# Second half of the attention heads: exponentials on ScalarE head by head, with the negated maximum as bias

## The chip, the cores and the metric

One core of one Trainium2 chip runs the whole program. The metric is the device time of one execution in microseconds; less is better. The kernel before took 471.52 us, the median of three runs (471.15 to 477.01).

## What is computed

Four decoder layers on x of 16 x 64 tokens by 128 features, each with a cross attention over a context of 16 x 64 tokens and a feed-forward part, every result scaled by a gate and added to x. The cross attentions of layer 1 and layer 2 are the two that the change touches. Both have 16 heads of 8 features; cut to what matters:

```
Q, K, V = projections of layernorm(x) and of the context, in 16 heads of 8
layer 1: scores = Q K^T * scale - slope[h] * (query_pos - key_pos)
         e = exp(scores - max(scores));  attn = e / (1 + sum(e))
layer 2: scores = rope(Q) rope(K)^T * scale;  attn = softmax(scores)
x = x + tanh(g) * (attn V) W_o^T
```

Each query sees the 64 keys of its own batch entry, so a tile of 128 queries (two batch entries) has scores of 128 x (16 heads x 64 keys) = 128 x 1024.

## The kernel before, in words

Both attentions run through one set of functions, `attend_tensor`, `attend_scalar`, `attend_vector` and `attend_pool`, one for each engine, called with `cross1` (layer 1, `biased`) and `cross2` (layer 2, `rope`). Each is a loop over steps s with a tile's stages set apart by fixed leads: in step s TensorE projects tile s, multiplies the scores of tile s-2 (`lead_s`), transposes the probabilities of tile s-3 (`lead_t`), multiplies them with the values and sums them for tile s-4 (`lead_pv`), and does the output projection of tile s-5 (`lead_out`). g is the tile counted through both attentions: 0 to 7 in the first, 8 to 15 in the second. The order of the work on each engine is that of these loops, written out by hand, with semaphores between the engines. SyncE's queue only loads inputs ahead of time and stores the result at the end.

The 16 heads of a tile are two halves of 8 heads, one PSUM bank each: 128 x 512 in bank 0 and in bank 1 (`S_BANK`). There is one such pair of banks, so the score matmuls L836 of a tile wait until the tile before has left both. For each half VectorE adds the position bias in place (L1004, first attention only), takes the maximum of each head (L1005, into `rowmax`, 8 columns a half), and subtracts it while writing from the bank to `probs` in SBUF (L1009), which raises `a_sub`. ScalarE then takes the exponential in place in `probs` (L968), which raises `a_exp`. `probs` has two buffers, tiles even and odd. TensorE transposes `probs` (L851), ScalarE copies the result to SBUF (L961), TensorE multiplies (L869, L874, L878), VectorE inverts the sums and multiplies with them (L1026, L1030), TensorE projects (L913), and VectorE adds to x (L990).

ScalarE's order in a step is: evacuate the projections of tile s-1 (L940, L941, L951), copy the transposed probabilities of tile s-3 (L961), the exponentials of tile s-2. VectorE's is: residual of an older tile, softmax of tile s-2, then inverse and product of tile s-4. GpSimd spreads the keys (L1069), which the score matmuls also need (`a_kbd`).

Around the end of the first attention the router of the next layer is mixed in: `router_tensor` transposes normalised rows (L1148) that VectorE writes (L1257); ScalarE's evacuations of it (L1197, L1200) stand behind the exponentials of the step. The first projections of the experts (`piece_tensor`) reuse banks 0 and 1 and wait for the last tile. In the second attention step 4 holds a late rotation of queries and keys (L1723 on TensorE, L1726 on VectorE). After it, `tail_tensor` starts the feed-forward part of layer 2 and waits for the last tile too.

Elsewhere ScalarE already has eight exponentials head by head: in the product-key layer (L747), 128 x 32 each, from a bank, with a pointer to a column as scale.

Of the kernel before, what the change touches and what calls it, by code (L numbers as in the profile page):

```python
# [19 lines left out]
ACT = mybir.ActivationFunctionType  # L20
ALU = mybir.AluOpType
AX = mybir.AxisListType

P = 128
BATCH, SEQ, DIM = 16, 64, 128
TOKENS = BATCH * SEQ
TILES = TOKENS // P
HEADS, HEAD_DIM = 16, 8
HALF = 512
# [48 lines left out]
def build(nc, d_x, d_ctx, d_ctxt, d_pack, d_gates, d_qpos, d_kpos, d_mask, d_keep, d_out):  # L78
    ctx = ExitStack()
    with ctx:  # L80
# [6 lines left out]
        bank = [ctx.enter_context(nc.psum_tensor(f"bank{i}", [P, HALF], F32)) for i in range(8)]  # L87
# [16 lines left out]
        PB = sb("probs", 2 * HEADS * SEQ)  # L104
# [9 lines left out]
        rowmax = sb("rowmax", HEADS)  # L114
# [664 lines left out]
        a_kbd, a_s, a_max, a_sub, a_exp = sem("a_kbd"), sem("a_s"), sem("a_max"), sem("a_sub"), sem("a_exp")  # L779
# [21 lines left out]
        S_BANK, PT_BANK, O_BANK, PJ_BANK, Y_BANK = (0, 1), (2, 3), 4, (5, 6), 7  # L801
# [11 lines left out]
        def attend_tensor(pe, A):  # L813
            for s in range(A.n + lead_out + 1):
# [3 lines left out]
                if 0 <= i < A.n:  # L818
                    g = A.first + i
                    if A.rope:  # L820
                        pe.wait_ge(rope_q, i // 4 + 1)
                        if i == 0:
                            pe.wait_ge(m_sub, 2 * BATCH)
                    else:
                        pe.wait_ge(a_q, g + 1)
                    pe.wait_ge(a_kbd, g + 1)
                    q0 = P * (g % RING_Q)
                    if g > 0:
                        pe.wait_ge(a_sub, 2 * g - 1)
                    if g > 0:  # L830
                        pe.wait_ge(a_sub, 2 * g)
                    for b in range(2):
                        for half in range(2):

                            rows = slice(SEQ * half, SEQ * half + SEQ)
                            ins = pe.matmul(bank[S_BANK[half]][SEQ * b:SEQ * b + SEQ, :],  # L836
                                            A.queries[rows, q0 + SEQ * b:q0 + SEQ * b + SEQ],
                                            A.keys[rows, i, b].rearrange("p h k -> p (h k)"),
                                            start=True, stop=True)
                            if b == 1:  # L840
                                ins.then_inc(a_s, 1)
                i = s - lead_t
                if 0 <= i < A.n:
                    g = A.first + i
                    for half in range(2):
# [3 lines left out]
                        for j in range(4):  # L849
                            at = 1024 * (g % 2) + HALF * half + P * j  # L850
                            ins = pe.transpose(bank[PT_BANK[half]][:, P * j:P * j + P], PB[:, at:at + P], ident)  # L851
# [4 lines left out]
                if 0 <= i < A.n:  # L856
                    g = A.first + i
# [8 lines left out]
                    for b in range(2):  # L866
                        for j in (0, 2, 4, 6, 1, 3, 5, 7):
                            at = 1024 * (g % 2) + P * j + SEQ * b
# [7 lines left out]
                    for j in (0, 2, 4, 6, 1, 3, 5, 7):  # L876
                        at = 1024 * (g % 2) + P * j
# [53 lines left out]
        def attend_scalar(a, A):  # L931
            for s in range(FIRST_BATCH if A.biased else A.n + lead_t + 1):
                i = s - 1
                if 0 <= i < A.n:
                    g = A.first + i
                    a.wait_ge(a_proj, g + 1)
                    pj, q0 = bank[PJ_BANK[g % 2]], P * (g % RING_Q)
                    if not A.rope:
                        if i >= AHEAD:
                            a.copy(KT[:, q0:q0 + P], pj[:, 0:P]).then_inc(a_k, 1)  # L940
                        a.mul(QT[:, q0:q0 + P], pj[:, P:2 * P], SCALE8).then_inc(a_q, 1)  # L941
                    if g >= RING_V:
                        a.wait_ge(a_pv, g - RING_V + 1)
                    for half in range(2):


                        rows = slice(SEQ * half, SEQ * half + SEQ)
                        src = pj[rows, 2 * P:4 * P].rearrange("p (m j c d) -> p m j c d", m=PAIRS_H, j=2, c=2)
                        dst = VMu[rows, g % RING_V].rearrange("p b j c -> p (b j c)")\
                            .rearrange("p (m x c d) -> p m x c d", m=PAIRS_H, x=4, c=2)  # L950
                        ins = a.copy(dst[:, :, 0:4:3, half, :], src[:, :, :, half, :])  # L951
                    ins.then_inc(a_v, 1)
                i = s - lead_t
                if 0 <= i < A.n:
                    g = A.first + i
                    for half in range(2):
                        a.wait_ge(a_t, 2 * g + half + 1)
                        if g >= 2:
                            a.wait_ge(a_pv, g - 1)
                        at = 1024 * (g % 2) + HALF * half  # L960
                        a.copy(PTB[:, at:at + HALF], bank[PT_BANK[half]][:, :]).then_inc(a_pt[half], 1)  # L961
                i = s - lead_s
                if 0 <= i < A.n:
                    g = A.first + i
                    for half in range(2):
                        a.wait_ge(a_sub, 2 * g + half + 1)
                        at = 1024 * (g % 2) + HALF * half
                        a.activation(PB[:, at:at + HALF], PB[:, at:at + HALF], ACT.Exp).then_inc(a_exp, 1)  # L968
                if A.biased and s == 2:
                    out_bias_scalar(a)  # L970
                    next_normalise_scalar(a, 1)
                elif A.biased and s == 3:
                    next_turn_scalar(a, 1)
                if A.rope and s == 3:
                    half_turned(a, 1, 7)
                if A.rope and s == 10:
                    turned_scalar(a, F_NORM, 0, 5)
                if A.biased:
                    router_scalar(a, s, EARLY)
                    router_scalar(a, s, LATE)  # L980
                    for n in first_pieces.get(s, ()):
                        piece_scalar(a, n)

        def attend_vector(v, o, A):
            for s in range(lead_s, A.n + lead_out + 2):
# [7 lines left out]
                if 0 <= i < A.n:  # L993
                    g = A.first + i
                    parts = []
                    for half in range(2):
                        at = 1024 * (g % 2) + HALF * half
                        parts.append((PB[:, at:at + HALF].rearrange("p (h k) -> p h k", h=8),
                                      bank[S_BANK[half]][:, :].rearrange("p (h k) -> p h k", h=8),
                                      rowmax[:, 8 * half:8 * half + 8]))  # L1000
                    for half, (probs, scores, m) in enumerate(parts):
                        v.wait_ge(a_s, 2 * g + half + 1)
                        if A.biased:
                            o.link(v.tensor_tensor(scores, scores, bias1[:, i, 8 * half:8 * half + 8, :], ALU.add))  # L1004
                        v.tensor_reduce(m, scores, AX.X, ALU.max).then_inc(a_max, 1)  # L1005
                        if g >= 2 and half == 0:
                            v.wait_ge(a_t, 2 * (g - 1))
                        v.wait_ge(a_max, 2 * g + half + 1)
                        v.tensor_tensor(probs, scores, m[:, :, None].to_broadcast([P, 8, SEQ]),  # L1009
                                        ALU.subtract).then_inc(a_sub, 1)  # L1010
                if A.rope and s == 2:
# [338 lines left out]
        def piece_tensor(pe, n):  # L1350
            q, kind, i = pieces[n]
            if n < 2:
                pe.wait_ge(a_sub, 2 * TILES)
            elif pieces[n - 2][1] == "q":
                pe.wait_ge(m_qd, pieces[n - 2][2] // 2 + 1)
            else:
                pe.wait_ge(m_ev, ev_count(n - 1))
            if n == 2 * PAIRS_H:
                wait_evacuated(pe, 0, 6)
                wait_evacuated(pe, 1, 4)  # L1360
            if n % QUARTER_PIECES == 0:
                pe.wait_ge(r_ht, nth(min(q, 2), 1, 1, 3))
            out = bank[piece_bank(n)]
            if kind == "V":
                at = SEQ * (4 * q + i)
                for rh in range(2):
                    ins = pe.matmul(out[SEQ * rh:SEQ * rh + SEQ, :], HT[:, at:at + SEQ], W("e_v", HALF * rh, HALF),  # L1367
                                    start=True, stop=True)
            else:
                ins = pe.matmul(out[:, 0:2 * P], W("e_k" if kind == "K" else "e_q", P * i, P),  # L1370
                                HT[:, 2 * P * q:2 * P * q + 2 * P], start=True, stop=True)
            ins.then_inc(m_pj, 1)
# [962 lines left out]
                pe.matmul(bank[k][:, :], ident, W("e_q", 0, HALF), start=True, stop=True)  # L2335

        def tail_tensor(pe):
            pe.wait_ge(a_sub, 4 * TILES)
            unit_tensor(pe, 0)
            for r in range(UNITS):  # L2340
                if r + 1 < UNITS:
# [368 lines left out]
```

## Time and profile before

| what | value |
|---|---|
| median of three runs | 471.52 us |
| the profiled execution's own time | 471.33 us |
| its span | 469.5 us |
| busy share TensorE matmul / VectorE / ScalarE / GpSimd | 85% / 78% / 47% / 38% |
| first attention, score matmuls | 78.8 to about 121.5 us |
| second attention, score matmuls | 304.1 to about 337.6 us |
| mean granted clock of TensorE | 0.953 |

The profile is one execution; its times count from the span's start. A line such as "L836" is a line of the kernel. In a timeline row, "[0.88 <-DVE probs L1009]" says that the engine sat idle for 0.88 us before the instruction and what released it; "x8" merges eight instructions, and the second number is then the time from the first one's start to the last one's end. PE is TensorE's matmul, PEld its weight load, DVE VectorE, ACT ScalarE, POOL GpSimd. A granted clock of 1.00 is 2.4 GHz, one of 0.50 is 1.2 GHz.

### The profile page before, as it was taken

How to read it: one execution, taken by the hardware profiler on the slowest of the kernel's cores; microseconds unless marked ns; L12 is line 12 of the kernel's file. 1: busy time of each engine (PE TensorE's matmuls, PEld its weight loads, DVE VectorE, ACT ScalarE, POOL GpSimd, SP SyncE). 2: the span in 40 equal slices, each digit the busy share in tenths (PEclk: the TensorE clock that was granted, in tenths of full speed). 3: DMA queues.
4: the chain of work that ended last, by engine and by line, in shares of the span. 5: the costliest groups of instructions: out<-in, count | busy, mean ns of one | idle time of the engine just before them, and what ended most of it. 6: DMA issues, size and time to landing. Idle time of an engine off the chain costs nothing. (4 is left out here: it accounts for less than half of the span.)

```text
span 469.5 us, 11084 instructions
## 1 busy us (share of the span) xinstructions
PE 401.1 (85%) x4306; PEld 270.4 (58%) x4312; DVE 364.9 (78%) x1106; ACT 219.2 (47%) x492; POOL 178.3 (38%) x185
## 2 busy tenths in 40 slices
PE   3885989798898798889998977869968998999896
PEld 2534866465565356656665665535645555665564
DVE  5798995799862869798889599779986987848563
ACT  1268863755324455464555243155534323744622
POOL 4202767334012348648777554656011301002010
PEclk9998899999768999999999799989999999999799
DMA  8900000000000000000000000000100000000000
GB/s 315 420 7 1 1 2 2 0 3 2 1 1 0 1 2 3 1 2 3 1 1 3 1 5 1 0 1 3 47 1 1 1 2 0 1 0 2 0 24 22
DMA packets 5063, 10.44 MB, mean 22 GB/s; under 512 B 530, under 2 KB 3730, under 8 KB 4628
## 3 DMA queue, kind: packets, MB, share of 16 engines
q1 hardware_dynamic: 5012, 9.74, 5.4%
q8 instruction: 34, 0.56, 0.5%
q14 instruction: 17, 0.14, 0.1%
HBM read 9.21 MB, written 0.52 MB: 21 GB/s over the span
## 5 line engine op out<-in xcount | busy, mean ns | idle before, releaser
L1370 PE MATMUL bank<-HT,pack 128*128 128x256 f32 x128 | 41.5, 440 | 10.4 <-ACT KBD L1383 8.1
L1419 POOL TENSOR_TENSOR scratch<-scratch,probs 128x512 f32<-128x512 f32 x28 | 35.3, 1270 | 17.4 <-ACT scratch L1392 17.3
L1370 PEld LDWEIGHTS bank<-HT,pack 128*128 128x128 f32 x128 | 22.4, 208 | 20.2 <-ACT KBD L1383 13.1
L968 ACT ACTIVATE probs<-probs 128x512 f32<-128x512 f32 x32 | 20.2, 631 | 24.2 <-DVE probs L1009 24.1
L1489 DVE TENSOR_TENSOR probsT<-bank,probs 128x512 f32<-128x512 f32 x32 | 20.5, 682 | 9.8 <-PE bank L1586 9.8
L1653 POOL TENSOR_TENSOR KT<-KT,KBD 128x512 f32<-128x512 f32 x16 | 16.7, 1042 | 27.0 <-DVE KBD L1478 26.6
L1462 DVE TENSOR_REDUCE rowmax<-bank 128x8 f32<-128x512 f32 x32 | 21.8, 680 | 5.8 <-PE bank L1540 5.6
L1629 ACT COPY probsT<-bank 128x512 f32<-128x512 f32 x32 | 18.7, 585 | 14.4 <-PE bank L1566 14.3
L1846 POOL TENSOR_SCALAR var_eps<-mean_var 128x4 f32<-128x4 f32 x6 | 1.7, 285 | 62.3 <-DVE mean_var L1836 62.3
L1005 DVE TENSOR_REDUCE rowmax<-bank 128x8 f32<-128x512 f32 x32 | 22.0, 686 | 3.4 <-PE bank L836 2.9
L1387 ACT COPY scratch<-bank 128x512 f32<-128x512 f32 x16 | 9.3, 585 | 31.8 <-PE bank L1367 31.8
L1666 POOL TENSOR_TENSOR QT<-probsT 128x256 f32<-128x256 f32 x32 | 22.5, 725 | 3.7 <-DVE probsT L1489 3.7
L961 ACT COPY probsT<-bank 128x512 f32<-128x512 f32 x32 | 17.5, 588 | 13.8 <-PE bank L851 13.7
L1009 DVE TENSOR_TENSOR probs<-bank,rowmax 128x512 f32<-128x512 f32 x32 | 22.1, 692 | 2.1
L851 PEld LDWEIGHTS bank<-pack,probs 128*128 128x128 f32 x128 | 15.1, 151 | 13.9 <-ACT probs L968 9.8
L1540 PEld LDWEIGHTS bank<-KBD,scratch 64*64 64x64 f32 x1024 | 16.6, 135 | 11.1 <-issue 11.1
L1069 POOL TENSOR_TENSOR scratch<-KT,pack 128x1024 f32<-128x1024 f32 x8 | 15.2, 1908 | 19.5 <-ACT KT L940 19.5
L696 PE MATMUL bank<-pack,scratch 128*128 128x128 f32 x128 | 19.7, 301 | 1.8 <-POOL scratch L767 1.7
L1955 PEld LDWEIGHTS bank<-pack,VM 128*128 128x128 f32 x144 | 18.7, 192 | 4.1 <-issue 2.6
L1586 PE MATMUL bank<-probsT,scratch 64*64 64x128 f32 x512 | 19.0, 284 | 1.7 <-ACT probsT L1629 1.6
L696 PEld LDWEIGHTS bank<-pack,scratch 128*128 128x128 f32 x128 | 17.5, 208 | 4.8 <-issue 3.7
L1843 POOL TENSOR_SCALAR var_eps<-mean_var 128x4 f32<-128x4 f32 x2 | 0.4, 193 | 51.5 <-DVE mean_var L1836 51.5
(378 smaller groups left out, 1112.0 us busy)
## 6 DMA issues: line engine op xcount, KB each, us to landing
pack<-in_pack SPq DMA_DIRECT2D x1, 2048.0 KB, 12.9
pack<-in_pack SPq DMA_DIRECT2D x1, 1736.0 KB, 17.5
pack<-in_pack SPq DMA_DIRECT2D x1, 1163.5 KB, 8.5
pack<-in_pack SPq DMA_DIRECT2D x1, 576.5 KB, 5.2
X<-in_x SPq DMA_DIRECT2D x1, 512.0 KB, 4.2
ctxT<-in_ctxt SPq DMA_DIRECT2D x1, 512.0 KB
pack<-in_pack SPq DMA_DIRECT2D x1, 512.0 KB, 13.5
QT<-in_ctx SPq DMA_DIRECT2D x1, 512.0 KB
```

The source lines that it names most:

```text
L696: ins = pe.matmul(out, pw[:, t % 2, h].rearrange("p i k -> p (i k)"), ident, start=(h == 0), stop=(h == PK_HEADS - 1))
L968: a.activation(PB[:, at:at + HALF], PB[:, at:at + HALF], ACT.Exp).then_inc(a_exp, 1)
L1005: v.tensor_reduce(m, scores, AX.X, ALU.max).then_inc(a_max, 1)
L1009: v.tensor_tensor(probs, scores, m[:, :, None].to_broadcast([P, 8, SEQ]), ALU.subtract).then_inc(a_sub, 1)
L1370: ins = pe.matmul(out[:, 0:2 * P], W("e_k" if kind == "K" else "e_q", P * i, P), HT[:, 2 * P * q:2 * P * q + 2 * P], start=True, stop=True)
L1419: g.tensor_tensor(qx[:, q % 2, i].rearrange("p b (s k) -> p b s k", s=2), qs[q_count(n) % 2].rearrange("p (b k) -> p b k", b=4)[:, :, None ...
L1462: o.link(v.tensor_reduce(m, scores, AX.X, ALU.max))
L1489: v.tensor_tensor(pair_o[rh].rearrange("p (h s k) -> p h s k", h=4, s=2), bank[3 + rh][:, :].rearrange("p (h s k) -> p h s k", h=4, s=2), ...
L1586: ins = pe.matmul(bank[3 + rh][SEQ * (i % 2):SEQ * (i % 2) + SEQ, at:at + P], vq[rows, q % 2, r, SEQ * (4 * hh + i):SEQ * (4 * hh + i) + SEQ],
L1629: a.copy(pair_pt[u % 2], bank[2][:, :]).then_inc(m_ptc, 1)
L1666: g.tensor_tensor(slots_summed(b - 1, rh), both[:, :, 0], both[:, :, 1], ALU.add)\
L1955: ins = pe.matmul(bank[ACC_BANK][:, P * i:P * i + P], act_t[r % 3][:, P * i:P * i + P], W("f_w2", P * e, P), start=(e == 0 and i == 0), st ...
```

## The change

For the second half of the heads (bank 1) VectorE no longer subtracts. It takes the maximum with its sign turned, which now raises `a_sub`, and ScalarE computes the exponential of each of the 8 heads by an instruction of its own, 128 x 64, read from the score bank and written to `probs`, with the head's column of `rowmax` as bias. Only the last of the eight raises `a_exp`. The first half stays as it was. What reuses the score banks (the next tile's scores, the experts' first projections, the layer behind the second attention) waits for `a_exp` in place of `a_sub`.

```diff
 attend_tensor
                     if g > 0:
                         pe.wait_ge(a_sub, 2 * g - 1)
                     if g > 0:
-                        pe.wait_ge(a_sub, 2 * g)
+                        pe.wait_ge(a_exp, 2 * g)
 attend_scalar
                     for half in range(2):
                         a.wait_ge(a_sub, 2 * g + half + 1)
                         at = 1024 * (g % 2) + HALF * half
-                        a.activation(PB[:, at:at + HALF], PB[:, at:at + HALF], ACT.Exp).then_inc(a_exp, 1)
+                        if half == 0:
+                            a.activation(PB[:, at:at + HALF], PB[:, at:at + HALF], ACT.Exp).then_inc(a_exp, 1)
+                        else:
+                            for h in range(8):
+                                ins = a.activation(PB[:, at + SEQ * h:at + SEQ * h + SEQ],
+                                                   bank[S_BANK[1]][:, SEQ * h:SEQ * h + SEQ], ACT.Exp,
+                                                   bias=rowmax[:, 8 + h:9 + h])
+                            ins.then_inc(a_exp, 1)
 attend_vector
+                        if half == 1:
+                            v.tensor_reduce(m, scores, AX.X, ALU.max, negate=True).then_inc(a_sub, 1)
+                            continue
                         v.tensor_reduce(m, scores, AX.X, ALU.max).then_inc(a_max, 1)
                         if g >= 2 and half == 0:
                             v.wait_ge(a_t, 2 * (g - 1))
-                        v.wait_ge(a_max, 2 * g + half + 1)
+                        v.wait_ge(a_max, g + 1)
                         v.tensor_tensor(probs, scores, m[:, :, None].to_broadcast([P, 8, SEQ]),
                                         ALU.subtract).then_inc(a_sub, 1)
 piece_tensor
-                pe.wait_ge(a_sub, 2 * TILES)
+                pe.wait_ge(a_exp, 2 * TILES)
 tail_tensor
-            pe.wait_ge(a_sub, 4 * TILES)
+            pe.wait_ge(a_exp, 4 * TILES)
```

## Rows read from the trace of the kernel before

**Rows 1.** The page, busy time of each engine over the span.

```profile
PE 401.1 (85%) x4306; PEld 270.4 (58%) x4312; DVE 364.9 (78%) x1106; ACT 219.2 (47%) x492; POOL 178.3 (38%) x185
```

**Rows 2.** Waits in the first attention, 78 to 126 us: engine line waited for, us, times, longest.

```profile
PE bank L836 <- DVE probs L1009: 3.7, 6, 1.5
```

**Rows 3.** Timeline, first attention, tile 1 to tile 2: start, us, engine, line, [idle before].

```profile
84.34 1.09 PE L836 MATMUL bank<-scratch,QT 64*64 64x512 f32 x8 [0.88 <-DVE probs L1009]
...
85.47 0.70 DVE L1004 TENSOR_TENSOR bank<-bank,KBD 128x512 f32<-128x512 f32 x1 [1.28 <-PE bank L836]
...
88.26 0.69 DVE L1005 TENSOR_REDUCE rowmax<-bank 128x8 f32<-128x512 f32 x1
...
88.99 0.69 DVE L1009 TENSOR_TENSOR probs<-bank,rowmax 128x512 f32<-128x512 f32 x1
...
89.71 0.63 ACT L968 ACTIVATE probs<-probs 128x512 f32<-128x512 f32 x1 [0.67 <-DVE probs L1009]
...
89.83 1.09 PE L836 MATMUL bank<-scratch,QT 64*64 64x512 f32 x8 [1.52 <-DVE probs L1009]
```

**Rows 4.** ScalarE's timeline: exponentials head by head, and a bias pointer at 512 columns.

```profile
25.32 2.55 ACT L716 ACTIVATE scratch<-bank,pack 128x512 f32<-128x512 f32 x4
...
45.28 1.51 ACT L747 ACTIVATE scratch<-bank,small 128x32 f32<-128x32 f32 x8
...
46.63 1.19 ACT L1089 ACTIVATE KBD<-QT 128x512 f32<-128x512 f32 x2
```

**Rows 5.** ScalarE's groups by form: busy us, mean ns of one, idle before.

```profile
L1383 ACT ACTIVATE KBD<-bank,pack 128x256 f32<-128x256 f32 x32 | 14.6, 472 | 8.3 <-PE bank L1370 8.3
...
L747 ACT ACTIVATE scratch<-bank,small 128x32 f32<-128x32 f32 x64 | 12.4, 323 | 0.6
...
L716 ACT ACTIVATE scratch<-bank,pack 128x512 f32<-128x512 f32 x4 | 2.5, 687 | 0.0
```

**Rows 6.** Timeline, first attention, from the scores of tile 6 to its end.

```profile
112.19 1.09 PE L836 MATMUL bank<-scratch,QT 64*64 64x512 f32 x8 [0.30 <-DVE probs L1009]
...
118.24 0.59 DVE L1257 TENSOR_SCALAR H<-X,mean_var,rstd 128x128 f32<-128x128 f32 x2
...
118.98 0.66 PE L1148 MATMUL bank<-pack,H 128*128 128x128 f32 x2 [2.69 <-DVE H L1257]
...
119.57 1.98 PE L836 MATMUL bank<-scratch,QT 64*64 64x512 f32 x8
...
121.61 0.70 DVE L1004 TENSOR_TENSOR bank<-bank,KBD 128x512 f32<-128x512 f32 x1 [1.33 <-PE bank L836]
...
125.92 0.63 ACT L968 ACTIVATE probs<-probs 128x512 f32<-128x512 f32 x1 [1.31 <-DVE probs L1009]
```

**Rows 7.** Windows: length, busy of PE, PEld, DVE, ACT, POOL, granted clock, DMA.

```profile
118.00:125.00 7.00, 6.02 (x52) 3.50 (x52) 5.46 (x11) 2.70 (x5) 0.00 (x0) 0.51 0.01 2
...
131.50:142.00 10.50, 10.50 (x75) 7.54 (x75) 5.79 (x28) 2.60 (x7) 0.93 (x2) 0.51 0.01 2
```

**Rows 8.** Timeline, second attention, score matmuls of tiles 1 to 7 and what releases them.

```profile
307.88 0.69 DVE L1009 TENSOR_TENSOR probs<-bank,rowmax 128x512 f32<-128x512 f32 x1
...
309.30 1.99 PE L836 MATMUL bank<-KBD,scratch 64*64 64x512 f32 x8 [3.48 <-POOL KBD L1069]
...
314.28 1.09 PE L836 MATMUL bank<-KBD,scratch 64*64 64x512 f32 x8
...
318.87 1.12 PE L1723 MATMUL bank<-HT,pack 128*128 128x512 f32 x2
...
319.93 1.09 PE L836 MATMUL bank<-KBD,scratch 64*64 64x512 f32 x8
...
324.05 1.09 PE L836 MATMUL bank<-KBD,scratch 64*64 64x512 f32 x8
...
327.35 0.69 DVE L1009 TENSOR_TENSOR probs<-bank,rowmax 128x512 f32<-128x512 f32 x1
...
336.52 1.09 PE L836 MATMUL bank<-KBD,scratch 64*64 64x512 f32 x8 [0.61 <-DVE probs L1009]
```

## The prediction

> **What bounds the kernel now.** I read four views, from coarse to fine. The page first: TensorE's matmuls are busy for 85% of the span and VectorE for 78%, ScalarE for 47% [rows 1]. These are averages over many stages; the change touches two of them, the first attention (scores of its eight tiles from 78.8 to 120.7 us) and the second (304 to 338 us). In the waits of the first attention there is one line that matters: the score matmuls L836 waited six times for the subtraction L1009, and for nothing that ScalarE does [rows 2]. The timeline shows how tight that ring is. From the scores of tile 1 at 84.34 to those of tile 2 at 89.83 are 5.49 us: the scores take 1.13 us until VectorE may start (85.47), VectorE does add, maximum and subtraction for the first bank and the same for the second, the last subtraction ends at 89.68, and the next scores start 0.15 us later [rows 3]. So here a tile costs what one round costs, whatever TensorE does in between: 1.13 + 4.21 + 0.15. Through the change the release of the score banks moves from VectorE's subtraction to ScalarE's exponentials, so the whole question is how long the part from the second maximum to the release of the bank is, before and after.
>
> **Part 1, the subtraction goes.** Sixteen subtractions of 0.69 us leave VectorE (one per tile; the first bank keeps its own). In the round that saves the step from the maximum at 88.26 to the subtraction at 88.99, then the subtraction and its hand-over: from the end of the second maximum (88.95) to the next scores (89.83) are 0.88 us today [rows 3]. The maximum is now negated. No row shows a negated one; whole-bank operations of VectorE take 0.70 (add), 0.69 (maximum) and 0.69 (subtraction) whatever they compute [rows 3], so I put its extra cost at 0, with 0.01 us a tile on either side. The wait a_max of the first bank changes only its number.
>
> **Part 2, eight exponentials for one.** Today's exponential of a half takes 0.63 us [rows 3]. The new ones are eight instructions of 128x64 from the bank, each with a pointer for its bias. The nearest rows are the eight exponentials head by head of the product-key layer, 128x32 from a bank with a pointer for the scale. One of them lasts 323 ns on average [rows 5], but they overlap: from the first at 45.28 to the next instruction at 46.63 are 1.35 us for eight, 0.169 us from start to start [rows 4]. A column costs (687 - 472) / 256 = 0.84 ns [rows 5], 32 columns more 0.027 us. That gives 0.196 us from start to start and some 0.33 us for the last: 7 x 0.196 + 0.33 = 1.70 us. Bounds: below, 64 columns can't be quicker than 32, so 7 x 0.169 + 0.32 = 1.50 us. Above, the four activations with a bias pointer at 512 columns take 2.55 us [rows 4], so (2.55 - 0.687) / 3 = 0.621 us from start to start; less 448 columns that is 0.245, and the eight take 7 x 0.245 + 0.33 = 2.05 us. Far above, without any overlap, 8 x 0.33 = 2.64 us. I take 1.70, because the row that it comes from differs only in 32 columns and in which operand is the pointer.
>
> The Trainium skill prices this form (ScalarE: Activation LUTs, section on what ACT_TABLE_LOAD costs): about 280 ns plus 0.833 ns a column with a bias pointer, successive ones overlapping by about 93 ns. For 64 columns that is 333 ns each and 240 ns from start to start, 2.01 us for eight: an estimate by that page. The trace agrees on one instruction's length and not on the overlap at 32 columns, where the page's formula gives 214 ns and the row 169. By the page the total would come out near the rival A below.
>
> **Part 3, the round.** The scores of the next tile now wait for the last exponential. From the end of the second maximum: 0.03 us to ScalarE (89.68 to 89.71 is today's [rows 3]), 1.70 us, and a hand-over to TensorE between those 0.03 and VectorE's 0.15, I take 0.09. That is 1.82 us against 0.88: +0.94 us a round. A round of the first attention becomes 4.61 (84.34 to 88.95) + 1.82 = 6.43 us. ScalarE is free for it: its exponential of the first half is over before the second maximum, its copies stand before that, and VectorE's reciprocal and product now fall into the exponentials, so they delay nothing. Behind the waiting score matmul in TensorE's queue stand transposes (they wait for the same exponentials anyway), values, sums, projections and the output of older tiles, about 4 us that fit into the round; they only move with it.
>
> **Part 4, the first attention.** Tile 0 to 1: +0.94. Tiles 1 to 6 took 112.19 - 84.34 = 27.85 us for five rounds, because the later ones also carried VectorE's reciprocal, product and residual; now 5 x 6.43 = 32.15, +4.30. Tile 6 to 7 is another case: 119.57 - 112.19 = 7.38 us, since the router's transpose L1148 stands ahead of the scores and waited 2.69 us for VectorE's L1257, which follows the softmax of tile 6 [rows 6]. With the new round L1257 starts at 4.61 + 0.03 us after the scores and L1148 0.74 us behind it (118.24 to 118.98), so it is done by 6.0 us and hidden behind the exponentials: the step is 6.43, -0.95. Sum so far +4.29. In that 2.69 us gap the granted clock fell from 2.4 to 1.2 GHz (0.51 over 118 to 125) and stayed there until about 125 [rows 7]; tile 7's add started 2.04 us after its scores (121.61) where 1.13 is normal [rows 6]. The new gap is some 1.3 us, then L1148, then 0.4 us; the gap of 1.52 us ahead of 89.83 cost no clock [rows 3]. I expect the clock to stay: -0.91. Tile 7's own last exponential comes 4.94 us after its add today (125.92 + 0.63 - 121.61), and 4.61 - 1.13 + 0.03 + 1.70 = 5.21 then, +0.27; its copies and the router behind it follow in ScalarE's order. First attention: 4.29 - 0.91 + 0.27 = +3.65, of which I take +3.3, since behind the old exponential ScalarE waited about half a microsecond for TensorE anyway.
>
> **Part 5, the second attention.** No addition of a bias here. Tile 1's scores wait for GpSimd's keys (L1069) at 309.30, while tile 0's second subtraction started at 307.88 [rows 8]; the new exponentials end at about 307.85 + 1.82 = 309.7, +0.4. Tile 1 to 2: +0.94, so +1.3. Tile 2 to 3 is set by the rotation L1723 (318.87), which waits for VectorE's product behind the softmax: that comes 0.7 us earlier relative to the tile, ends at about 320.6, and the exponentials end at 320.7: +0.8. Tiles 3 to 7 took 4.12 and then (336.52 - 324.05) / 3 = 4.16 us; the new round is 3.27 (second maximum ends where the subtraction starts, 327.35 - 324.05 less 0.03) + 1.82 = 5.09: +0.97 and 3 x 0.93. Tile 7 starts +4.6. What follows it in the chain, statistics, norm and router of the next layer, stands behind the softmax in VectorE's list and gets 0.7 back: +3.9.
>
> **Sum.** 3.3 + 3.9 = +7.2 us. The profiled execution took 471.33 us (span 469.5, 1.8 around it), 0.2 below the median of 471.52, so I make the sum against it: 478.5 us, 1.5% slower. What would not show: 11 us less VectorE work, since VectorE is idle while the ring waits for ScalarE.
>
> **Rivals.** A: the pointer costs what it costs at 512 columns. Eight exponentials are then 2.05 us, +0.35 for each of some 15 rounds (8 and 7): +5.3 us, 484 us, slower by 2.6%. For it speaks the bias pointer in that row (the scale pointer of the 32-column row may be cheaper); against it that the 32-column row is the nearer shape. It is also where the page quoted above leads. B: no overlap, 2.64 us: 15 x 0.94 = +14 us, 492.6 us; the 1.35 us for eight speak against it. C, the other side: the clock. It is at the lower of its two levels, 1.2 GHz, from about 118.3 to 125 and again for 10.5 us from 131.5 [rows 7]. If the calmer end of the first attention kept both stretches at full rate, and all their time were TensorE's, half of 17 us, 8.5 us, would come back: 478.5 + 0.9 (already counted) - 8.5 = 470.9 us, just not slower. It decides only if over 8 of these 8.5 us are real; against it, VectorE and ScalarE work in those stretches at their own pace, and TensorE's idle time grows by about 1 us a round, which could as well cost clock (+1 to +2 us, 480).
>
> **Chances.** Forecast (474.5 to 480.9): 0.66. A 0.25, B 0.04, C 0.05. The range reaches from the lower bound of the exponentials (15 x 0.2 = 3.0 less, 475.5) with a little clock to A with a little more: 474.5 to 485. A measurement of this kernel can tell about 2% from no change, so bounds are 462.1 and 481.0: faster 0.01, within 0.69, slower 0.30.
>
> **What would show it.** Right: the score matmuls wait for ScalarE's new line, rounds of about 6.4 us (5.5 to 5.6 before) in the first and 5.1 us (4.16) in the second attention, eight exponentials in about 1.7 us, L836 of tile 7 at 1.09 us and not 1.98. Wrong: rounds unchanged (the exponentials are hidden somewhere), 7 us and more (rival A or B), or half the clock for long stretches of either attention.

## The result, and the profile after

The changed kernel takes 484.61 us, the median of four runs (483.94 to 485.05); the kernel before took 474.26 us in the four runs beside it (471.15 to 477.07). The ratio is 1.022 with a 95% interval of 1.013 to 1.031. It is slower, as forecast, but 6 us above the forecast of 478.5, and the interval lies on both sides of the 2% within which the forecast put it with 0.69. The time is inside the stated range (474.5 to 485) by 0.4 us only, and outside the band of the forecast itself (474.5 to 480.9): the upper end of the range was taken from rival A, whose cost was not what came. That it fell inside is in part luck. The four runs before lie in two pairs (471.15 and 471.52, 477.01 and 477.07), and ratios here leave out runs more than 1.5% above the fastest of their kernel. Against the 471.33 us that the forecast was added to, the change is +13.3 us where +7.2 was forecast. The two profiled executions took 485.05 and 471.33 us, with spans of 483.3 and 469.5: 13.8 us apart. Those two traces are compared here. (Lines move: L1004, L1005 and L1009 of before are L1011, L1015 and L1019 after; the negated maximum is L1013, the eight exponentials L972, the first half's L969.)

The waits of the first attention in the kernel after (78 to 132 us; engine line waited for, us, times, longest):

```profile
DVE bank L1011 <- PE bank L836: 16.1, 8, 3.1
...
PE bank L836 <- ACT probs L972: 10.9, 7, 2.8
```

The wait for the subtraction [rows 2] has become a wait for the eight exponentials, and VectorE, which used to be the busy member of the ring, now idles in it. Before, its wait for the scores was (78 to 126 us):

```profile
DVE bank L1004 <- PE bank L836: 5.8, 4, 2.0
```

The timeline of one round of the first attention after, tile 4 to tile 5:

```profile
105.19 1.09 PE L836 MATMUL bank<-scratch,QT 64*64 64x512 f32 x8 [1.27 <-ACT probs L972]
...
106.32 0.70 DVE L1011 TENSOR_TENSOR bank<-bank,KBD 128x512 f32<-128x512 f32 x1 [1.61 <-PE bank L836]
...
108.57 0.63 ACT L969 ACTIVATE probs<-probs 128x512 f32<-128x512 f32 x1 [0.60 <-DVE probs L1019]
...
109.18 0.69 DVE L1013 TENSOR_REDUCE rowmax<-bank 128x8 f32<-128x512 f32 x1
...
109.91 1.75 ACT L972 ACTIVATE probs<-bank,rowmax 128x64 f32<-128x64 f32 x8 [0.70 <-DVE rowmax L1013]
...
111.80 1.09 PE L836 MATMUL bank<-scratch,QT 64*64 64x512 f32 x8 [1.28 <-ACT probs L972]
```

This answers to [rows 3]: the add starts 1.13 us behind the scores, the second maximum ends at 109.87, the eight last from 109.91 to 111.66, the next scores start 0.14 us later. A round is 6.61 us (forecast 6.43; before 5.49 to 5.63). All seven steps of the first attention are 6.5 to 6.6 us, also the one to tile 7. The groups by form, with the mean in ns:

```profile
L972 ACT ACTIVATE probs<-bank,rowmax 128x64 f32<-128x64 f32 x128 | 28.0, 330 | 5.6 <-DVE rowmax L1013 5.6
```

One exponential of 128x64 lasts 330 ns, as forecast, and eight take 1.75 us: (1.75 - 0.33) / 7 = 0.203 us from start to start, where I had put 0.196 from [rows 4, 5]. The negated maximum costs 0.69 us like the plain one.

The second attention after, the odd step, tile 1 to 2, and one ordinary round:

```profile
314.52 1.98 PE L836 MATMUL bank<-KBD,scratch 64*64 64x512 f32 x8 [4.02 <-ACT probs L972]
...
316.55 0.69 DVE L1015 TENSOR_REDUCE rowmax<-bank 128x8 f32<-128x512 f32 x1 [1.81 <-PE bank L836]
...
317.34 0.69 DVE L1019 TENSOR_TENSOR probs<-bank,rowmax 128x512 f32<-128x512 f32 x1
...
318.44 0.59 ACT L961 COPY probsT<-bank 128x512 f32<-128x512 f32 x1 [0.27 <-PE bank L851]
...
318.92 0.63 ACT L969 ACTIVATE probs<-probs 128x512 f32<-128x512 f32 x1
...
319.45 1.74 ACT L972 ACTIVATE probs<-bank,rowmax 128x64 f32<-128x64 f32 x8
...
321.34 1.09 PE L836 MATMUL bank<-KBD,scratch 64*64 64x512 f32 x8 [1.29 <-ACT probs L972]
...
332.06 1.09 PE L836 MATMUL bank<-KBD,scratch 64*64 64x512 f32 x8 [1.01 <-ACT probs L972]
...
337.20 1.09 PE L836 MATMUL bank<-KBD,scratch 64*64 64x512 f32 x8 [1.00 <-ACT probs L972]
```

The ordinary round is 5.14 us (forecast 5.09, before 4.16 [rows 8]). Tile 1 to 2 took 6.82 us against 4.98: VectorE was done with the first subtraction at 318.03, but ScalarE stood at the copies of the transposes, late because TensorE ran at 1.2 GHz, and the eight, ready to go at 318.63, began at 319.45.

Where the 13.8 us lie, by the starts of the score matmuls in both traces:

| stretch | before | after | difference | forecast |
|---|---|---|---|---|
| first attention, tile 0 to 7 | 40.79 | 46.22 | +5.4 | +4.3 |
| tile 7 to the second attention | 184.57 | 183.80 | -0.8 | -1.0 |
| second attention, tile 0 to 7 | 32.38 | 38.67 | +6.3 | +4.6 |
| from there to the end of the span | 132.98 | 135.81 | +2.8 | -0.7 |
| sum (first start +0.0) | | | +13.8 | +7.2 |

### The profile page after: what moved, and what is told of

The parts are those of the page before. It is cut to its first block and busy times, and to the rows that moved or that the text cites. A ratio compares the mean times of both kernels' runs of the same rounds, so it can differ in the third digit from the quotient of the medians.

```text
span 483.3 us, 11186 instructions
## 1 busy us (share of the span) xinstructions
PE 405.5 (84%) x4312; PEld 273.6 (57%) x4312; DVE 355.7 (74%) x1090; ACT 235.9 (49%) x604; POOL 178.6 (37%) x185
## 5 line engine op out<-in xcount | busy, mean ns | idle before, releaser
L972 ACT ACTIVATE probs<-bank,rowmax 128x64 f32<-128x64 f32 x128 | 28.0, 330 | 5.6 <-DVE rowmax L1013 5.6
L1472 DVE TENSOR_REDUCE rowmax<-bank 128x8 f32<-128x512 f32 x32 | 21.8, 680 | 6.7 <-PE bank L1550 6.6
L1011 DVE TENSOR_TENSOR bank<-bank,KBD 128x512 f32<-128x512 f32 x16 | 11.1, 695 | 16.1 <-PE bank L836 16.1
L851 PE MATMUL bank<-pack,probs 128*128 128x128 f32 x128 | 19.4, 296 | 1.4 <-ACT probs L972 1.4
L1015 DVE TENSOR_REDUCE rowmax<-bank 128x8 f32<-128x512 f32 x16 | 11.0, 690 | 12.4 <-PE bank L836 12.1
```

What stands on the lines that cost most here:

```text
L972: ins = a.activation(PB[:, at + SEQ * h:at + SEQ * h + SEQ], bank[S_BANK[1]][:, SEQ * h:SEQ * h + SEQ], ACT.Exp, bias=rowmax[:, 8 + h:9 + h])
L1472: o.link(v.tensor_reduce(m, scores, AX.X, ALU.max))
```

## The experiments

Theory R, the ring: the time comes from the score banks being released by the last of eight exponentials. Rival W: it comes from ScalarE's longer work as such. Rival C: a large part is TensorE's clock. Ratios are to the kernel before, run beside each on the same chip.

**Half of the change.** `first_only` and `second_only` keep the old form in the other attention:

```diff
-                        if half == 0:
+                        if half == 0 or not A.eight:
...
-                        if half == 1:
+                        if half == 1 and A.eight:
```

> The change in the first attention alone; the second as before. Ring theory (a round lasts until ScalarE's last exponential releases the bank): rounds of 6.6 us in the first attention, 4.15 in the second, the score matmul of tile 7 of the first about 5.5 us later than before, the total about 4 to 5 us above the kernel before. If the clock or the later stages made the 13.8 us, this run adds less than 2 or more than 8.

> The change in the second attention alone. Ring theory: rounds of 5.15 us there, and with the first attention's own share (4 us) the two parts should add up to the whole: about 8 to 9 us above the kernel before. Of these, 5 to 6 are rounds; 1 to 3 more come behind it (the normalisation queued behind VectorE's reciprocal of tile 6, and TensorE at 1.2 GHz after the longer gap). If the parts don't add up, the second attention's extra hangs on where the first one ends.

Measured: first_only 476.94 us, ratio 1.012 (1.004 to 1.021); second_only 479.71 us, 1.018 (1.011 to 1.025). Rounds of 6.60 to 6.61 us in the first attention (one of 7.43, with its scores at 1.2 GHz) and 4.12 to 4.16 in the second, and the other way round 5.48 to 5.63 and 5.14. The medians are 5.4 and 8.2 us above the 471.56 beside them, 13.5 us together, near the 13.8 us between the two profiled executions (by the spans of their own profiled executions the parts are 4.1 and 7.8 us). In second_only the tile 1 to 2 step of the second attention is again 6.82 us: it doesn't hang on the first attention. The steady rounds of each part fell where the ring theory put them.

**The eight without holding the bank.** `sub_kept_eight` is the kernel before, with these lines for the second half's exponential:

```diff
+                            for h in range(8):
+                                head = PB[:, at + SEQ * h:at + SEQ * h + SEQ]
+                                ins = a.activation(head, head, ACT.Exp, scale=W("ones", 0, 1))
+                            ins.then_inc(a_exp, 1)
```

> Subtraction and its release of the bank as before; only ScalarE's exponential of the second half is cut into eight (128x64, in place in SBUF, with a pointer to a column of ones as scale). ScalarE then does as much as in the changed kernel. Ring theory: rounds as before (5.5 and 4.15 us), since the eight no longer hold the bank: within 2 us of the kernel before. Rival (ScalarE's longer work itself is what costs): rounds of 6 us and more and 8 us or more in total.

Measured: 478.17 us, ratio 1.013 (1.007 to 1.020): more than the 2 us expected. Its timeline, first attention:

```profile
95.93 1.09 PE L836 MATMUL bank<-scratch,QT 64*64 64x512 f32 x8
...
101.27 0.95 DVE L1032 RECIPROCAL inverse<-bank 128x128 f32<-128x128 f32 x1
...
101.38 2.02 ACT L973 ACTIVATE probs<-probs,pack 128x64 f32<-128x64 f32 x8 [1.28 <-DVE probs L1015]
...
101.59 1.09 PE L836 MATMUL bank<-scratch,QT 64*64 64x512 f32 x8
```

The scores start 0.21 us into the eight, and the round is 5.66 us, 0.1 more than before, though the eight now take 2.02 us. In the second attention the steady rounds are 4.10 to 4.16 us, but for one of 4.55, and the step from tile 1 to 2 is 5.74 us (4.98 before). So ScalarE's work as such hardly lengthens a round; rival W falls for the rounds. It does not fall for the whole time: 6.6 us, half of what the change costs, are there although the banks are released as before. Tile 7 of the first attention starts at 119.96, 0.4 us later than before, 4.3 us more come between there and the second attention, 1.1 in it and 1.2 behind it. At the end of the first attention ScalarE's longer work does hold TensorE, ahead of the second half of tile 7's transposes, where the kernel before had no gap:

```profile
127.48 0.66 PE L851 MATMUL bank<-pack,probs 128*128 128x128 f32 x4 [1.98 <-ACT probs L973]
```

The windows of sub_kept_eight and then of the kernel before (busy of the five engines, then the granted clock, DMA share, GB/s):

```profile
128.00:142.00 14.00, 13.78 (x129) 10.24 (x128) 8.73 (x39) 2.90 (x9) 2.78 (x6) 0.51 0.01 1
148.00:163.00 15.00, 12.44 (x96) 6.95 (x98) 8.86 (x40) 2.51 (x8) 5.43 (x6) 0.54 0.01 2
```

```profile
128.00:142.00 14.00, 13.25 (x131) 9.45 (x131) 8.54 (x38) 3.90 (x10) 2.79 (x6) 0.63 0.00 1
148.00:163.00 15.00, 11.46 (x106) 5.78 (x106) 10.09 (x41) 5.35 (x12) 5.07 (x5) 0.89 0.00 1
```

Where before had 0.63 and 0.89 it has 0.51 and 0.54, both stretches at 1.2 GHz almost throughout. Matmul by matmul, this kernel falls behind the kernel before by 1.0 us between 128 and 133 us, by 1.7 us between 150 and 163 and by 2.6 us between 205 and 210.5, each time while its clock is at 1.2 GHz and the other's is not, and it gets 0.9 us back from 260 to 280. So the 4.3 us are lost at the lower clock. That the gap of 1.98 us is what brought the clock down is not shown.

**One instruction in place of eight.** `one_exp` is the changed kernel with

```diff
-                            for h in range(8):
-                                ins = a.activation(PB[:, at + SEQ * h:at + SEQ * h + SEQ],
-                                                   bank[S_BANK[1]][:, SEQ * h:SEQ * h + SEQ], ACT.Exp,
-                                                   bias=rowmax[:, 8 + h:9 + h])
+                            a.activation(PB[:, at:at + HALF], bank[S_BANK[1]][:, :], ACT.Exp,
+                                         bias=minus_half[:, 0:1], scale=1e-3).then_inc(a_exp, 1)
```

> The changed kernel, but the second half's exponential is one instruction of 128x512 from the bank with a pointer as bias (a constant column, scale 0.001, so the values of that half are not the reference's). It leaves out the head's own maximum as bias and seven instructions. Ring theory: 0.69 us in place of 1.75 between the maximum and the release, rounds 1.05 us shorter than the changed kernel's: 5.5 us in the first attention and 4.1 in the second, total within 2 us of the kernel before. Rival (the hand-over to ScalarE or the read from the bank costs, not the number of instructions): rounds stay at 6 us and more.

Measured: 465.59 us, ratio 0.987 (0.982 to 0.993). The timeline of its first attention:

```profile
93.33 0.69 DVE L1010 TENSOR_REDUCE rowmax<-bank 128x8 f32<-128x512 f32 x1
...
94.06 0.69 ACT L971 ACTIVATE probs<-bank,minus_half 128x512 f32<-128x512 f32 x1 [0.70 <-DVE rowmax L1010]
...
94.89 1.09 PE L836 MATMUL bank<-scratch,QT 64*64 64x512 f32 x8 [0.44 <-ACT probs L971]
```

Rounds of 5.48 to 5.56 and 4.07 to 4.12 us. Same release by ScalarE, same hand-overs, one instruction of 0.69 us in place of 1.75: the round is 1.06 us shorter than the changed kernel's. So a round loses by the number of instructions in the ring, and not because ScalarE releases the bank. The total was expected within 2 us of the kernel before and came out 6 us below it: a miss. Of the 20.6 us between its span (462.7) and the changed kernel's, 13.4 lie in the two attentions; the rest lies outside them, with a mean clock of 0.963 against 0.943. This kernel leaves out each head's own maximum in the second half, so it is no version to use.

**Giving each bank its own wait.** `split_waits` on the changed kernel, `split_before` on the kernel before (there with `a_sub` for both):

```diff
-                    if g > 0:
-                        pe.wait_ge(a_sub, 2 * g - 1)
-                    if g > 0:
-                        pe.wait_ge(a_exp, 2 * g)
-                    for b in range(2):
-                        for half in range(2):
+                    for half in range(2):
+                        if g > 0:
+                            pe.wait_ge(a_sub if half == 0 else a_exp, 2 * g - 1 + half)
+                        for b in range(2):
```

> The changed kernel, but the score matmuls go bank by bank, and each bank has its own wait: bank 0 for VectorE's subtraction, bank 1 for the eight exponentials. Then the next tile's first half is multiplied, and VectorE works on it, while ScalarE is at the eight. Ring theory: rounds of 5.4 to 5.7 us in the first attention and 4.1 to 4.4 in the second, so 8 us or more come back: 470 to 476 us. If the eight cost by their place on ScalarE and not by holding the banks, the time stays near the changed kernel's 484.

> The kernel before with the same order of the score matmuls, bank by bank, each behind its own subtraction. Control: what the order alone does. VectorE works 5 to 5.5 us of a round there already, so at most 0.2 us a round is to be had: 468 to 473 us. If it gains as much as split_waits does over the changed kernel, the order is worth it by itself and says nothing on the eight exponentials.

Measured: split_waits 477.49 us, ratio 1.012 (1.003 to 1.022), so 7 us of the changed kernel's time came back where at least 8 was expected. The first attention's steady rounds fell to 5.26 us. split_before 468.72 us, 0.994 (0.989 to 0.998): the order alone is worth 0.6%. The gain on the changed kernel is larger, so the joint wait cost it more than it cost the kernel before. But the second attention's rounds stayed near 5.0 us, not 4.1 to 4.4: a miss. Its timeline in split_waits shows why not less:

```profile
332.09 0.64 ACT L967 ACTIVATE probs<-probs 128x512 f32<-128x512 f32 x1
...
332.62 1.75 ACT L970 ACTIVATE probs<-bank,rowmax 128x64 f32<-128x64 f32 x8
```

The subtraction that the first waits for had ended at 331.10; ScalarE was at the two copies L959 until 332.2. A second ring had taken over: last exponential, scores of bank 1, transposes, copies, exponentials.

**Moving the copies behind the exponentials** on ScalarE, the whole block of the transposes' copies, `split_reorder` with split and `reorder_only` with joint waits:

```diff
-                i = s - lead_t
-                if 0 <= i < A.n:
...
-                        a.copy(PTB[:, at:at + HALF], bank[PT_BANK[half]][:, :]).then_inc(a_pt[half], 1)
                 i = s - lead_s
                 if 0 <= i < A.n:
...
                             ins.then_inc(a_exp, 1)
+                i = s - lead_t
+                if 0 <= i < A.n:
...
+                        a.copy(PTB[:, at:at + HALF], bank[PT_BANK[half]][:, :]).then_inc(a_pt[half], 1)
```

> Split waits, and ScalarE takes the exponentials of tile s-2 ahead of the copies of the transposed probabilities of tile s-3. Queue theory: in split_waits the second attention's rounds stayed at 5.0 us because the first half's exponential stood behind those two copies (1.07 us), which wait for transposes, which wait for the scores behind the last eight. With the copies moved behind, rounds of the second attention fall to 4.1 to 4.4 us, 4 us or more of the total come back over split_waits: 469 to 473 us. Rival (VectorE or TensorE hold the split round at 5.0): rounds stay at 5.0.

> The changed kernel with the same move on ScalarE and joint waits. Ring theory: its rounds wait for the eight exponentials from the second maximum on, and the copies lie ahead of that, so rounds stay at 6.6 and 5.15 us. Only tile 1 to 2 of the second attention (6.82 us, where late copies held up the exponentials) should fall to about 6. Total 482 to 485 us, against 484.6. If it falls by 4 us or more, the place of the copies was a main cause.

Measured: split_reorder 478.64 us, ratio 1.012 (1.002 to 1.022); reorder_only 488.27 us, 1.035 (1.023 to 1.046). The first is a miss: rounds of the second attention, by the starts of the second maximum, are 4.10, 5.05, 4.11 and 4.50 us, so every other round did fall to 4.1, but the total didn't move against split_waits. What holds the longer ones stays open. In reorder_only the rounds stayed at 6.61 and 5.20 us, as the ring theory says, and tile 1 to 2 fell by 0.7 us (6.10 against 6.82). The total, 482 to 485 us by the expectation, still rose by 3.7 us. In its profiled execution 1.2 us are lost before the first attention starts, where its code is the same, 0.8 in it (one round of 7.39 us with its scores at 1.2 GHz) and 2.9 between tile 7 and the second attention; 0.5 come back in that one and 1.7 behind it. At the end of the first attention the copies now stand behind 0.63 + 1.75 = 2.4 us of exponentials with no steady round to hide them; that this is the reason for the 2.9 us is argued and not shown. So the place of the copies was no main cause, and gained nothing by the move.

**One maximum for eight heads, one exponential.** `joint_second` takes it in the second attention, where softmax allows it, for both halves; `joint_split` adds the split waits:

```diff
+                        if A.rope:
+                            v.tensor_reduce(rowmax[:, 8 * half:8 * half + 1], bank[S_BANK[half]][:, :], AX.X,
+                                            ALU.max, negate=True).then_inc(a_sub, 1)
+                            continue
...
+                            a.activation(PB[:, at:at + HALF], bank[S_BANK[half]][:, :], ACT.Exp,
+                                         bias=rowmax[:, 8 * half:8 * half + 1]).then_inc(a_exp, 1)
```

> The kernel before, but in the second attention both halves take one maximum over their 512 scores and one exponential of 128x512 from the bank with it as bias (softmax doesn't depend on which number is subtracted). No subtraction there, no eight instructions. Ring theory: from the second maximum to the release 0.03 + 0.69 + 0.14 us, as long as with the subtraction, and 0.7 us less in the first half, so TensorE's own work bounds the round at 4.07 us: 468 to 471 us, at or a little below the kernel before.

> joint_second with the score matmuls bank by bank, each bank with its own wait: both gains together. Split_before took 0.6% off the kernel before. Ring theory: the first attention as in split_before (mean round 5.3 us), the second bound by TensorE at 4.07 us: 466 to 470 us, below the kernel before and the changed one.

Measured: joint_second 472.32 us, ratio 0.996 (0.992 to 1.001); its ordinary rounds are 4.09 to 4.12 us, with no idle time of TensorE ahead of their scores. joint_split 470.62 us, ratio 1.002 (0.997 to 1.007). Both are level with the kernel before, and both medians lie above what was expected (468 to 471 and 466 to 470 us): there TensorE bounds the round, and 0.05 us a round is all that was left. Of the kernels that do the whole computation, split_before is the only one whose interval lies below the kernel before.

**The clock.** `fill_tail` and `fill_first` add two matmuls that nothing reads to the changed kernel, the one ahead of L1870 behind the second attention, the other ahead of L1158 in the step to tile 7:

```diff
+                    for _ in range(2):
+                        pe.matmul(bank[5][:, :], ident, W("rows", 0, HALF), start=True, stop=True)
                     four_turn(pe, F_NORM, h_half(0), 5)
```

> The changed kernel plus two matmuls of 128x512 whose result nothing reads, into bank 5 behind the second attention, in the gap of 1.33 us that TensorE has ahead of L1870. Clock theory: behind that gap the granted clock fell to 1.2 GHz from about 357 to 364 us and the first expert matmuls came 1.5 us late; with the gap filled it stays at 2.4 GHz there and 1 to 2 us come back (483 us). Rival (the lateness behind the second attention is a wait for VectorE and ScalarE): no change, or 0.3 us slower.

> The changed kernel plus two such matmuls into bank 5 ahead of the router's transpose L1158, in the gap of 1.24 us of the first attention's step to tile 7. Clock theory: the scores of tile 7 take 1.09 us and not 1.98, the add starts 1.13 us after them and not 2.03, and 1 to 2 us come back (483 us). Rival: the clock falls all the same, since the gap of 0.86 us ahead of the scores stays, and the time doesn't change.

Measured: fill_tail 484.75 us, ratio 1.027 (1.022 to 1.032); fill_first 485.69 us, 1.029 (1.024 to 1.034). No change in the medians against the changed kernel's 484.61, and yet each did its work on the spot. The changed kernel, end of the first attention and behind the second, then fill_first and fill_tail at those places:

```profile
124.00:129.00 5.00, 4.14 (x46) 2.23 (x48) 2.84 (x6) 2.02 (x8) 0.00 (x0) 0.66 0.00 0
357.00:364.00 7.00, 7.00 (x64) 5.09 (x64) 3.85 (x17) 2.37 (x4) 0.00 (x0) 0.51 0.00 0
```

```profile
124.00:129.00 5.00, 4.43 (x71) 2.56 (x70) 3.74 (x7) 2.81 (x10) 0.00 (x0) 1.00 0.01 3
149.00:163.00 14.00, 11.77 (x94) 6.74 (x96) 7.87 (x38) 2.42 (x6) 4.43 (x6) 0.52 0.01 2
```

```profile
356.00:363.00 7.00, 5.57 (x70) 3.49 (x68) 5.09 (x24) 2.72 (x4) 0.00 (x0) 1.00 0.00 0
```

In fill_first the clock stays at 2.4 GHz at tile 7, its scores take 1.09 us and the add follows 1.13 us behind. But 20 us later it is at 1.2 GHz for almost all of 14 us. In fill_tail the stretch behind the second attention is at 2.4 GHz, and the first expert matmul L1936 (L1938 there) starts 12.6 us behind the scores of tile 7 and not 14.0 (359.70 - 347.14 against 361.46 - 347.49). In the kernel before it is 12.4 us (348.96 - 336.52). So the clock cost 1.4 us there. Between tile 7 and 148 us fill_first's profiled execution gained 2.3 us on the changed kernel's, and it lost 2.8 us by 162, in the stretch at 1.2 GHz. For fill_tail the total can't tell: its four runs lie 4 us apart (481.78 to 485.79). The expectation was right on the spot and wrong on the total.

## Why the prediction was right or wrong

**The ring** was right, and its sizes nearly so: the eight at 1.75 us (1.70), the second attention's round at 5.14 (5.09). The first attention's round is 0.18 us above the forecast: 0.05 in the eight, 0.05 in the hand-over to TensorE (0.14, where I took 0.09), 0.07 ahead of the second maximum (2.86 us from the add's start against 2.79). Over the five rounds and the step to tile 7 that is the +1.1 of the table. one_exp and sub_kept_eight show the mechanism from both sides, for the rounds. The sum as a whole was too small by 6.6 us of the 13.8, all misses to one side: 1.1 in the first attention, 0.2 behind it, 1.7 in the second and 3.5 from there on.

**"I expect the clock to stay"** (part 4) failed. The step to tile 7 became 6.61 us, and L1158 was hidden, as forecast:

```profile
123.75 0.41 PE L1158 MATMUL bank<-pack,H 128*128 128x128 f32 x2 [1.24 <-DVE H L1267]
...
125.02 1.98 PE L836 MATMUL bank<-scratch,QT 64*64 64x512 f32 x8 [0.86 <-ACT probs L972]
...
127.05 0.70 DVE L1011 TENSOR_TENSOR bank<-bank,KBD 128x512 f32<-128x512 f32 x1 [1.99 <-PE bank L836]
```

The gaps were as small as forecast (1.24 and 0.86 us), and the clock fell all the same: 1.98 us as in [rows 6]. From [rows 3] I had concluded that a gap of 1.5 us costs nothing; it doesn't follow. The length of a gap alone didn't tell in either direction: the gap ahead of tile 2's scores was longer and cost no clock in the changed kernel, and in fill_first, with the same code up to there, the clock fell at the gap ahead of tile 1's scores, which cost none in the changed kernel (85.43). The first row is the changed kernel's, the second fill_first's.

```profile
91.97 1.09 PE L836 MATMUL bank<-scratch,QT 64*64 64x512 f32 x8 [2.76 <-ACT probs L972]
```

```profile
84.77 1.99 PE L836 MATMUL bank<-scratch,QT 64*64 64x512 f32 x8 [1.93 <-ACT probs L972]
```

So the rows gave "I expect the clock to stay" too little ground. That the stretch from tile 7 to the second attention came out at -0.8 (forecast -1.0) is then no confirmation: the -0.9 of the clock isn't in it, and other things, among them shorter slow stretches there (124 to 129, 138 to 146 and 152 to 156 us, against [rows 7]), made it up. Against them stands one stretch that the kernel before doesn't have, 206.8 to 210.2 us at 1.2 GHz, in which the changed kernel falls 1.6 us further behind.

**Part 5, tile 1 to 2** failed: +1.8 us where +0.9 was said. I had given the second attention's ScalarE queue no thought there; at 1.2 GHz the transposes are late, the copies hold ScalarE, and the first half's exponential and the eight stand behind them (shown in the timeline above; reorder_only takes 0.7 us of it away). The step from tile 2 to 3 failed too: it became 0.1 us shorter (5.56 against 5.65), not 0.5. The rotation L1733 starts 4.51 us behind the scores of tile 2 (325.85 - 321.34), where L1723 started 4.59 behind them before. In both traces it starts as the projection L809 ahead of it in TensorE's order ends (318.21 + 0.66, 325.26 + 0.66), with no gap, so TensorE's own queue set it and not VectorE's product, and what VectorE saves bought nothing. The four rounds from tile 3 to 7 came at +4.0 where +3.8 was said.

**"Gets 0.7 back"** (part 5) failed. VectorE's list indeed ran 0.7 us earlier, but then it waited:

```profile
352.54 0.66 PE L851 MATMUL bank<-pack,probs 128*128 128x128 f32 x4 [1.03 <-ACT probs L972]
...
354.28 0.96 DVE L1036 RECIPROCAL inverse<-bank 128x128 f32<-128x128 f32 x1 [0.88 <-PE bank L878]
...
355.97 1.00 PE L1870 MATMUL bank<-pack,H 128*128 128x128 f32 x4 [1.33 <-DVE H L1864]
...
361.46 1.91 PE L1936 MATMUL bank<-HT,pack 128*128 128x512 f32 x2
```

TensorE's transposes of tile 7 wait for the last eight (352.54); the products of tile 6 stand behind them in its order, VectorE's reciprocal L1036 waits for those, and the normalisation that opens the next layer (L1864) stands behind the reciprocal. L1870 starts 8.48 us behind the scores of tile 7, as before (8.4), not 0.7 earlier. In addition TensorE's clock fell behind that gap, +1.4 us by fill_tail, and 1.1 us more are lost from 438.9 to 443 us, in a stretch at 1.2 GHz whose matmuls ran at 2.4 GHz before; the kernel before and then the changed one:

```profile
427.16 1.06 PE L2144 MATMUL bank<-pack,KBD 128*128 128x128 f32 x8
```

```profile
439.93 1.91 PE L2154 MATMUL bank<-pack,KBD 128*128 128x128 f32 x8
```

So of the stretch's +2.8 only 0.1 is the chain itself and nearly all the rest is the clock. At +2.8 in place of -0.7 it is the largest single miss: 0.8 for the time that was to come back, 2.7 for a term that the sum did not have.

**Rival A** was the nearest in its total (484) but not in its reason: it wanted 2.05 us for the eight, and they took 1.75. By the Trainium skill (ScalarE: Activation LUTs, section What ACT_TABLE_LOAD costs) this form takes an estimated 240 ns from start to start. The trace has 203, between that and the 169 of the 32-column row, and the measurement decides. Rival B's 2.64 us was far off. Rival C's extra clock went the other way: mean 0.943 against 0.953. The prediction had named that other way, at +1 to +2 us, and left it out of the sum.

## What to carry to other kernels

When a wait moves to another engine, price the whole ring from scores to scores, and count every instruction that now stands between the last reader's start and its release; the busy shares (ScalarE 47%) didn't show it here. Here cutting one exponential into eight, to save 0.69 us of VectorE, put some 1.05 us more into a ring that had no slack. Look also at what stands behind the waiting instruction at the two ends of a pipelined loop, where no steady round hides it. And leave room in the range for the clock on both sides: outside the rounds it was the larger error here.

## What the runs showed that I had not expected

The eight in place in SBUF are dearer than the eight from a bank. The eight of 128x64 take 2.02 us from SBUF (sub_kept_eight, pointer as scale) and 1.75 us from the bank (pointer as bias), while one lasts 335 and 330 ns: 0.241 against 0.203 us from start to start, 38 ns more each. The kind of pointer hardly explains it: with a scale pointer from a bank, [rows 4] gave 0.196 us for 64 columns. That they are in place is not separated from where they read. The Trainium skill (VectorE: DVE Perf Modes, section on the TRN2 errata of SBUF-source operations) has a fixed cost of 224 cycles for ScalarE from SBUF and 172 from PSUM, which is an estimated 43 ns at 1.2 GHz. The distance from start to start here agrees with that, the 5 ns between the lengths of single instructions do not.

The clock goes with differences of more than 1% between runs of one kernel. The kernel before ran between 467.8 us at a mean granted clock of 0.960 and 478.7 at 0.928, and within each kernel the time grew by about 0.24 us for each us at 1.2 GHz (span times twice what the clock lacks to 1, over 117 runs of all kernels). That is a correlation. By that slope the changed kernel's 10 us more at 1.2 GHz in its trace (54.6 against 44.4) are 2 to 3 of its 13.8 us. On the spot the lower clock costs more where TensorE is busy throughout: 1.1 us in the 3.4 us from 438.9 us on. Filling one gap kept the clock up there; in fill_first it didn't shorten the run.
